# Padding the exponentials' slots a stage earlier, in memory shared with context tiles

## The chip, the cores and the metric

One core of a Trainium2 chip runs the whole program. The metric is the device time of one execution in microseconds, as the median of several runs. TensorE multiplies matrices, VectorE and ScalarE work element by element on SBUF and PSUM, GpSimd (POOL in the rows) on SBUF alone, and SP mostly issues DMA transfers. Each engine takes its own queue of instructions in order, and semaphores join the queues.

## The reference, cut to what matters

The layer has four sublayers, each added to the residual x (16 batches of 56 tokens, 256 wide): a cross-attention over 16 x 1500 context rows with 16 heads of 16, a mixture of experts, a decayed context summary, and a second mixture of experts. The change lies in the first one:

```python
q = transpose(((x @ Wq + bq).reshape(1, B * N, H, hd)) * scale, (0, 2, 1, 3))
kv = (cond @ Wkv + bkv).reshape(1, -1, 2, H, hd)      # all 24000 keys for all 896 tokens
q, k = _fq_sym(q, axis=-1), _fq_sym(k, axis=-1)        # scale = largest |x| / 127, round, scale back
v = _fq_sym(v, axis=2)                                 # one scale per head and column, over all keys
attn = softmax(einsum('bhqd,bhkd->bhqk', q, k), axis=-1)
attn = _fq_unsigned(attn, axis=-1)                     # rounded to 255 steps of the row's largest
out = einsum('bhqk,bhkd->bhqd', attn, v)
```

The softmax needs the largest score of each row first, so the kernel sweeps the keys twice for each head: a first sweep for the maxima, a second for the exponentials and the sums.

## The kernel before, in words

The program is a sequence of stages with a barrier of all engines after each: queries, keys and values, attention, the two expert blocks.

**Keys and values** (`keys_and_values`). The 24000 context rows are taken in 48 groups (NGEN) of 4 tiles of 125 rows. TensorE's loop runs over n up to NGEN + 2: it projects group n to keys and values (`project`, lines 550 and 552, banks psk and psv), turns the parts of group n - 3 into rows (`turn`, line 569, two banks pst) and multiplies the rows of group n - 4 with head 0's queries (`pieces`, line 597, seven blocks of 128 queries for a group, in the two banks ps1). So in the last three passes there are no projections left, and score blocks and transposes alternate. VectorE reads each score block for its maximum (`maximum`, line 658) and gives the bank back by s_free; it also finds the keys' scales, rounds the keys, and takes the largest values (`value_top`, `value_seen`, lines 673 and 684). GpSimd scales the rounded keys (line 803), takes what the first part leaves (line 808), and the low part (line 790); ScalarE makes the first and the middle part (lines 874 and 878), copies turned rows out of the banks (line 846) and stores them. A key is kept as three bf16 parts in this way; the low part of a group has to be there before TensorE turns it. After group 47, GpSimd splits the scales (`scale_parts`) and makes the value scales' maximum over the partitions (`partition_all_reduce`, line 815), VectorE makes v_scale and its inverse (lines 690 and 691), and GpSimd quantises the first chunk of values. After the last maximum VectorE's `head_max` (line 393) combines them, TensorE turns the result into rows, and the stage ends with a barrier.

**Attention** (`attention`). The keys come in 8 chunks of 24 tiles, so there are 192 steps for each head. In a step TensorE makes some two score blocks of the next head's first sweep (line 1194, four banks; the wait for a free one is s1_free at line 1193) and two half blocks of the present head's second sweep (line 1163); ScalarE turns the latter into exponentials in one of eight slots e (line 1429); GpSimd rounds a slot (line 1658); TensorE multiplies rounded and unrounded slots with values (lines 1213 and 1218) some five steps later; VectorE takes the maximum of each first-sweep block (line 1461). Rows 96 to 127 of a slot lie partly beyond the 125 keys of a tile: a constant (OFFSET) has to be there, in the row after the last key, for the sums. VectorE writes it at the start of the stage:

```python
            for i in range(SLOTS):
                dve_done(dve.memset(e[i][3 * QUAD:, :, :], OFFSET))
                dve.sem_inc(pads_ready, 1)
```

`dve_done` and `pool_done` make the engine wait until its own instruction has written. ScalarE waits for pads_ready before it writes the rest of a slot for the first time. GpSimd's own start-up there clears zt and makes head_sel (lines 1674 to 1685).

## Time and profile before

| | |
|---|---|
| Median of 3 runs | 5034.47 us (5031.49 to 5034.72) |
| The profiled execution | 5034.77 us, of which 5032.4 us are the profile's span |
| TensorE busy | 4779.5 us, 95% |
| VectorE busy | 4102.6 us, 82% |
| ScalarE busy | 3918.5 us, 78% |
| GpSimd busy | 3670.1 us, 73% |

A timeline row gives the start in us, the duration in us, the engine (PE TensorE, DVE VectorE, ACT ScalarE; a q behind the name is its queue), the line, the operation, what it writes and reads, and how many instructions were merged; in brackets stands how long the engine was idle before it and what ended that. "PEq L1193" there means the instruction ahead on TensorE's own queue at line 1193, which is a wait for a semaphore. In rows of stretches PEclk is the clock granted to TensorE, as a share of 2.4 GHz. A matmul row's end is modelled, so starts are safer than ends.

### The profile page before, as it was taken

How to read it: one execution, taken by the hardware profiler on the slowest of the kernel's cores; microseconds unless marked ns; L12 is line 12 of the kernel's file. 1: busy time of each engine (PE TensorE's matmuls, PEld its weight loads, DVE VectorE, ACT ScalarE, POOL GpSimd, SP SyncE). 2: the span in 40 equal slices, each digit the busy share in tenths (PEclk: the TensorE clock that was granted, in tenths of full speed). 3: DMA queues.
4: the chain of work that ended last, by engine and by line, in shares of the span. 5: the costliest groups of instructions: out<-in, count | busy, mean ns of one | idle time of the engine just before them, and what ended most of it. 6: DMA issues, size and time to landing. Idle time of an engine off the chain costs nothing. (4 is left out here: it accounts for less than half of the span.)

```text
span 5032.4 us, 167293 instructions
## 1 busy us (share of the span) xinstructions
PE 4779.5 (95%) x53753; PEld 2022.4 (40%) x53753; DVE 4102.6 (82%) x7054; ACT 3918.5 (78%) x6650; POOL 3670.1 (73%) x3907
## 2 busy tenths in 40 slices
PE   4999998999999999999999999999999999887979
PEld 3666653333333333333333333333333333224645
DVE  4888788989989898989898998989898989673242
ACT  0555557999999999999999999999999999881110
POOL 1777776888888888888888888888888888751000
PEclk7999998999999999999999999999999999998989
DMA  2455541111111111111111111111111111432000
GB/s 65 149 156 163 171 137 49 32 30 33 33 30 33 33 30 31 35 31 32 32 32 30 33 33 30 33 34 28 34 32 31 33 33 50 145 105 84 35 1 8
DMA packets 222963, 270.06 MB, mean 54 GB/s; under 512 B 34300, under 2 KB 202900, under 8 KB 221380
## 3 DMA queue, kind: packets, MB, share of 16 engines
q1 hardware_dynamic: 168771, 205.60, 14.6%
q10 hardware_dynamic: 53376, 53.76, 3.4%
q8 instruction: 490, 8.03, 0.7%
q14 instruction: 326, 2.66, 0.2%
HBM read 174.76 MB, written 82.97 MB: 51 GB/s over the span
## 5 line engine op out<-in xcount | busy, mean ns | idle before, releaser
L1429 ACT ACTIVATE e<-ps_sweep,sk 125x448 f32<-125x448 f32 x6144 | 3504.4, 634 | 229.3 <-ACTq L1428 128.7
L1461 DVE TENSOR_REDUCE unit_max<-ps_sweep 128x1 f32<-128x500 f32 x5040 | 3033.4, 670 | 264.6 <-DVEq L1460 238.1
L1658 POOL TENSOR_SCALAR r<-e 125x896 f32<-125x896 f32 x2976 | 2786.0, 952 | 598.8 <-POOLq L1657 535.2
L1163 PE MATMUL ps_sweep<-q,k 54*128 54x448 bf16 x5760 | 1862.8, 354 | 8.0 <-ACT e L1429 1.0
L1218 PE MATMUL ps_av<-e,zt 126*17 126x224 f32 x24576 | 1709.8, 353 | 0.0
L1194 PE MATMUL ps_sweep<-k,q 48*128 48x500 bf16 x5040 | 1555.8, 378 | 23.9 <-PEq L1193 19.7
L1213 PE MATMUL ps_av<-r,vt 125*16 125x224 f16 x12288 | 852.4, 267 | 23.8 <-PEq L1204 13.7
L1194 PEld LDWEIGHTS ps_sweep<-k,q 48*128 48x128 bf16 x5040 | 316.9, 94 | 1065.9 <-issue 1060.7
L1163 PEld LDWEIGHTS ps_sweep<-q,k 54*128 54x128 bf16 x5760 | 529.9, 93 | 516.3 <-issue 404.4
L1218 PEld LDWEIGHTS ps_av<-e,zt 126*17 126x17 f32 x24576 | 627.7, 96 | 0.9 <-issue 0.3
L1213 PEld LDWEIGHTS ps_av<-r,vt 125*16 125x16 f16 x12288 | 300.1, 85 | 717.7 <-issue 717.5
L1817 ACT ACTIVATE gate<-ps_sweep 128x448 f32<-128x448 f32 (+1 forms) x74 | 40.2, 544 | 327.8 <-ACTq L1816 327.8
L658 DVE TENSOR_REDUCE unit_max<-ps_first 128x1 f32<-128x500 f32 x336 | 219.9, 670 | 86.8 <-DVEq L657 85.8
L1757 PE MATMUL ps_sweep<-hT,gu_w 128*128 128x448 f32 (+1 forms) x592 | 257.3, 558 | 3.7 <-PEq L1795 3.7
L552 PE MATMUL ps_k<-wkv,cx 128*125 128x256 f32 x768 | 253.3, 412 | 0.0
L1828 DVE TENSOR_TENSOR weighted<-ps_sweep,gate 128x448 f32<-128x448 f32 (+1 forms) x74 | 46.2, 625 | 242.9 <-DVEq L1827 242.9
L552 PE MATMUL ps_v<-wkv,cx 128*125 128x256 f32 x768 | 233.0, 386 | 0.0
L419 POOL TENSOR_SCALAR vt<-vr 125x192 f16<-125x192 f32 x256 | 227.0, 887 | 0.4 <-POOLq L101 0.4
L830 ACT ACTIVATE vb<-ps_v 125x512 f32<-125x512 f32 x96 | 57.3, 597 | 213.9 <-ACTq L828 213.8
L846 ACT ACTIVATE krows<-ps_krows 128x1000 bf16<-128x1000 bf16 x192 | 184.8, 1007 | 47.7 <-ACTq L845 47.7
L803 POOL TENSOR_TENSOR kq<-kparts,k_scale 125x1024 f32<-125x1024 bf16 x48 | 96.4, 2009 | 111.2 <-POOLq L789 105.8
L413 POOL TENSOR_TENSOR vr<-vr,v_inv 125x192 f32<-125x192 f32 x256 | 156.0, 609 | 10.8 <-issue 10.5
(243 smaller groups left out, 2986.3 us busy)
## 6 DMA issues: line engine op xcount, KB each, us to landing
k_rows<-krows ACTq DMA_DIRECT2D x48, 1000.0 KB, 6.7
k<-k_rows SPq DMA_DIRECT2D x408, 93.8 KB
k<-k_rows SPq DMA_DIRECT2D x120, 281.2 KB
cx<-in_ctxT SPq DMA_DIRECT2D x48, 500.0 KB, 4.2
v_raw<-vb SPq DMA_DIRECT2D x24, 1000.0 KB
vr<-v_raw SPq DMA_DIRECT2D x128, 187.5 KB
cb<-in_ctxT SPq DMA_DIRECT2D x16, 1500.0 KB, 6.5
gu_w<-in_gu SPq DMA_DIRECT2D x5, 1536.0 KB, 10.9
```

The source lines that it names most:

```text
L419: pool_done(pool.tensor_scalar(x[:, tiles, :], vr[:, tiles, :], ROUND, ROUND, ALU.add, ALU.subtract))
L552: last = [pe.matmul(ps[:, i, :], cx[u][:, c, tile], wkv[:, c, lo:lo + DIM], start=(c == 0 and lo > 0), stop=(c == NC - 1)) for ps, lo in h ...
L658: top = dve.tensor_reduce(unit_max[:, b, n:n + 1], ps1[(n * NQB + b) % 2][:, 0:GK], axis=AX.X, op=ALU.max)
L846: copied = act.activation(rows[u][:, :, i * KT:(i + 1) * KT], pst[copied_turns.next()][:, :, 0:KT], ACT.Copy)
L1163: pe.matmul(score_bank(i, g, False)[:, 0:HALF], k2[u][:, i * KT:i * KT + P], q2[y][:, g * HALF:(g + 1) * HALF], start=True, stop=True, til ...
L1194: pe.matmul(ps[:, 0:SB], q1[y][rows, b * QB:(b + 1) * QB], k1[u][rows, at * SB:(at + 1) * SB], start=True, stop=True, tile_position=(ROWS1 ...
L1213: pe.matmul(psav[c:c + HDIM, lo:hi], vt[u][:, i + s, :], words[:, g, 2 * lo:2 * hi:2], start=False, stop=False, skip_group_check=True, til ...
L1218: last = pe.matmul(psav[c:c + WIDE, lo:hi], zt[u][0:ONES_ROW + 1, i + s, :], e[(i + s) % SLOTS][0:ONES_ROW + 1, g, lo:hi], start=False, st ...
L1429: act.activation(e[i % SLOTS][0:KT, g, :], score_bank(i, g, both)[0:KT, 0:HALF], ACT.Exp, scale=sk[u][:, i:i + 1]).then_inc(e_wrote, 1)
L1461: top = dve.tensor_reduce(unit_max[:, b, j * NPIECE + at:j * NPIECE + at + 1], ps[:, 0:SB], axis=AX.X, op=ALU.max)
L1658: pool.tensor_scalar(r[i % SLOTS][:, :, :], e[i % SLOTS][0:KT, :, :], 1.0, HALFWORD, ALU.mult, ALU.add)\
L1757: last = pe.matmul(ps[0:n, 0:HALF], ffn.gu_w[:, x, at:at + n], hT[:, c, g * HALF:(g + 1) * HALF], start=(c == 0), stop=(c == NC - 1))
```

## The change

Four things are done. The eight exponential slots become one tile, e_home, which is allocated before the key stage; in that stage the context tiles cx, the weights wkv, one of the two value buffers and one of the two kq buffers lie in it. The constant rows are written by GpSimd in the key stage, once SP has seen the last store out of that value buffer (home_free), between the last subtraction and the last low part; VectorE's memsets and ScalarE's waits in the attention stage go. From group 44 on the score blocks of the key stage use four banks, two of them the key banks, which are then unused, and TensorE's order in the last three passes is written out: two tiles turned, three blocks, two tiles turned, four blocks. The largest values over the partitions are found by TensorE transposes, a VectorE maximum and TensorE matmuls with the identity instead of GpSimd's all-reduce.

The diff, without declarations of semaphores, unchanged calls and the lines that only rename a bank:

```diff
+SLOTS = 8
-    v_all = sbuf(key_st, "v_all", [KT, DIM])
+    e_home = sbuf(key_st, "e_home", [P, SLOTS, 2, HALF])
...
-        wkv = sbuf(st, "wkv", [P, NC, 2 * DIM])
+        home = e_home[:, :, :, :].rearrange("p s g n -> p (s g n)")
+        cx = [home[:, u * NC * GK:(u + 1) * NC * GK].rearrange("p (c n) -> p c n", c=NC) for u in range(3)]
+        lo = 3 * NC * GK
+        wkv = home[:, lo:lo + NC * 2 * DIM].rearrange("p (c n) -> p c n", c=NC)
+        lo += NC * 2 * DIM
+        vb = [home[0:KT, lo:lo + VGEN * DIM].rearrange("p (h t d) -> p h t d", h=HEADS, d=HDIM),
+              sbuf(st, "vb1", [KT, HEADS, VGEN, HDIM])]
+        lo += VGEN * DIM
+        kq = [home[0:KT, lo:lo + GEN * DIM].rearrange("p (t d) -> p t d", d=DIM), sbuf(st, "kq1", [KT, GEN, DIM])]
...
-        psk = [psum(st, f"ps_k{i}", [KT, 2, DIM]) for i in range(2)]
-        psv = [psum(st, f"ps_v{i}", [KT, 2, DIM]) for i in range(2)]
+        ps_k = [psum(st, f"ps_k{i}", [P, BANK]) for i in range(2)]
+        ps_v = [psum(st, f"ps_v{i}", [P, BANK]) for i in range(2)]
+        psk, psv = ([x[0:KT, :].rearrange("p (t n) -> p t n", n=DIM) for x in banks] for banks in (ps_k, ps_v))
+        tops_turned, turned_tops = ps_v[0][:, 0:NC * KT].rearrange("p (c k) -> p c k", k=KT), ps_v[1][0:KT, 0:DIM]
+        v_most = sbuf(st, "v_most", [P, NC])
+        v_wide = sbuf(st, "v_wide", [P, NC, KT])
...
+        def first_bank(n, b):
+            if n < NGEN - 4:
+                return ps1[(n * NQB + b) % 2]
+            return (ps1[0], ps1[1], ps_k[0], ps_k[1])[((n - NGEN + 4) * NQB + b) % 4]
...
+                    if g == NGEN // 2 - 1:
+                        sp.wait_ge(v_out[1 - g % 2], 16).then_inc(v_out[1 - g % 2], -16)
+                        sp.sem_inc(home_free, 1)
...
+            def turn_tops():
+                pe.wait_ge(v_free, 2).then_inc(v_free, -2)
+                pe.wait_ge(v_amax_ready, 1).then_inc(v_amax_ready, -1)
+                for c in range(NC):
+                    last = pe.transpose(tops_turned[:, c, :], v_amax[:, c * P:(c + 1) * P], ident[0:KT, 0:KT])
+                last.then_inc(v_turned, 1)
+
+            def spread_tops():
+                pe.wait_ge(v_most_ready, 1).then_inc(v_most_ready, -1)
+                for c in range(NC):
+                    last = pe.matmul(turned_tops[:, c * P:(c + 1) * P], v_wide[:, c, :], ident[:, :], start=True, stop=True)
+                last.then_inc(v_all_ready, 1)
+
-            for n in range(NGEN + 3):
+            no_piece = pieces(-1)
+            for n in range(NGEN):
                 piece = pieces(n - 4)
                 for p in range(2):
                     project(n, p, piece)
                     turn(n - 3, 2 * p, piece)
-                if in_stage(n - 3) and batch_of(n - 3) is not None and n - 3 < NGEN - 1:
+                if in_stage(n - 3) and batch_of(n - 3) is not None:
                     turn_scales(batch_of(n - 3))
+            for n in range(NGEN - 3, NGEN):
+                piece = pieces(n - 1)
+                turn(n, 0, no_piece)
+                for b in range(3):
+                    piece(b)
+                turn(n, 2, no_piece)
+                for b in range(3, NQB):
+                    piece(b)
+                if n == NGEN - 2:
+                    turn_tops()
+                if n == NGEN - 1:
+                    spread_tops()
...
+            def largest_values():
+                dve.wait_ge(v_turned, 1).then_inc(v_turned, -1)
+                dve_done(dve.tensor_reduce(v_most[:, :], tops_turned, axis=AX.X, op=ALU.max))
+                dve.tensor_copy(v_wide[:, :, :], v_most[:, :].rearrange("p (c o) -> p c o", o=1).to_broadcast([P, NC, KT]))\
+                   .then_inc(v_most_ready, 1)
...
-                dve_done(dve.tensor_scalar(v_scale[:, :], v_all[:, :], 1.0 / QMAX, TINY, ALU.mult, ALU.max))
+                dve_done(dve.tensor_scalar(v_scale[:, :], turned_tops, 1.0 / QMAX, TINY, ALU.mult, ALU.max))
...
             scaled_keys(2 * NGEN - 1)
+            dve.sem_inc(s_free, 2)
             quantised(2 * NGEN - 1)
...
+                elif n == NGEN - 3:
+                    largest_values()
                 elif n == NGEN - 2:
                     value_scales()
...
-                pool.tensor_tensor(r4, q4, part(0, n), ALU.subtract).then_inc(rest_ready, 1)
+                left = pool.tensor_tensor(r4, q4, part(0, n), ALU.subtract)
                 if n < NGEN - 1:
+                    left.then_inc(rest_ready, 1)
                     scale_parts(n)
+                else:
+                    pool_done(left)
+                    pool.sem_inc(rest_ready, 1)
+            pool.wait_ge(home_free, 1).then_inc(home_free, -1)
+            for i in range(SLOTS):
+                pool_done(pool.memset(e_home[3 * QUAD:, i, :, :], OFFSET))
             low_part(NGEN - 1)
             scale_parts(NGEN - 1)
             pool.sem_inc(scales_ready, 1)
-            pool.wait_ge(v_amax_ready, 1).then_inc(v_amax_ready, -1)
-            pool.partition_all_reduce(v_all[:, :], v_amax[:, :], KT, bass.bass_isa.ReduceOp.absmax)\
-                .then_inc(v_all_ready, 1)
             pool.wait_ge(v_inv_ready, 1).then_inc(v_inv_ready, -1)
...
-        e = [sbuf(st, f"e{i}", [P, 2, HALF]) for i in range(SLOTS)]
+        e = [e_home[:, i, :, :] for i in range(SLOTS)]
...
-                if pads:
-                    act.wait_ge(pads_ready, 1).then_inc(pads_ready, -1)
...
-            for i in range(SLOTS):
-                dve_done(dve.memset(e[i][3 * QUAD:, :, :], OFFSET))
-                dve.sem_inc(pads_ready, 1)
```

## Rows read from the trace of the kernel before

**Rows 1.** Busy time of each engine by stretches, with granted clock and DMA

```profile
core 0: us, PE busy (x) PEld busy (x) DVE busy (x) ACT busy (x) POOL busy (x), PEclk, DMA share, GB/s
700.00:720.00 20.00, 20.00 (x116) 13.24 (x114) 15.93 (x29) 11.34 (x13) 16.50 (x15) 1.00 0.40 126
...
740.00:760.00 20.00, 13.18 (x74) 6.77 (x71) 12.02 (x16) 8.30 (x9) 5.71 (x6) 0.50 0.43 135
...
780.00:800.00 20.00, 10.13 (x52) 3.29 (x56) 14.73 (x27) 7.21 (x13) 7.97 (x16) 0.50 0.12 31
...
820.00:840.00 20.00, 19.91 (x269) 7.07 (x258) 18.38 (x33) 19.02 (x34) 16.24 (x19) 1.00 0.21 44
```

**Rows 2.** VectorE's timeline, start of attention: start, duration, instruction, [idle before <-releaser]

```profile
780.71 0.81 DVE L1635 MEMSET e<- 32x896 f32 x1 [1.75 <-PEq L77]
...
789.49 0.81 DVE L1635 MEMSET e<- 32x896 f32 x1 [0.45 <-DVEq L97]
...
790.88 5.35 DVE L1461 TENSOR_REDUCE unit_max<-ps_sweep 128x1 f32<-128x500 f32 x9
```

**Rows 3.** TensorE's timeline at the start of attention

```profile
781.02 0.57 PE L1194 MATMUL ps_sweep<-k,q 48*128 48x500 bf16 x1 [3.46 <-PEq L1193]
...
791.70 0.57 PE L1194 MATMUL ps_sweep<-k,q 48*128 48x500 bf16 x1 [8.52 <-PEq L1193]
...
797.48 0.41 PE L1213 MATMUL ps_av<-r,vt 125*16 125x224 f16 x4
...
802.80 0.37 PE L1194 MATMUL ps_sweep<-k,q 48*128 48x500 bf16 x1
```

**Rows 4.** ScalarE's timeline at the start of attention

```profile
792.65 2.98 ACT L1429 ACTIVATE e<-ps_sweep,sk 125x448 f32<-125x448 f32 x5 [8.37 <-ACTq L1428]
```

**Rows 5.** GpSimd's timeline over the end of the key stage and after

```profile
739.69 2.12 POOL L808 TENSOR_TENSOR krest<-kq,kparts 125x1024 f32<-125x1024 f32 x1 [0.24 <-POOLq L807]
752.26 2.13 POOL L790 TENSOR_TENSOR kparts<-krest,kparts 125x1024 bf16<-125x1024 f32 x1 [10.45 <-POOLq L789]
...
762.94 1.16 POOL L815 PARTITION_ALL_REDUCE v_all<-v_amax  x1 [6.26 <-issue]
...
784.61 0.39 POOL L1685 TENSOR_SCALAR_AFFINE_SELECT head_sel<-head_sel 16x256 f32<-16x256 f32 x1 [0.16 <-POOLq L101]
792.14 0.94 POOL L1658 TENSOR_SCALAR r<-e 125x896 f32<-125x896 f32 x1 [7.14 <-POOLq L1657]
```

**Rows 6.** ScalarE's timeline in the key stage's end

```profile
751.04 1.05 ACT L878 ACTIVATE kparts<-krest 125x1024 bf16<-125x1024 f32 x1
```

**Rows 7.** TensorE's timeline in the key stage's end

```profile
748.48 0.57 PE L597 MATMUL ps_first<-krows,q 48*128 48x500 bf16 x1 [2.92 <-PEq L596]
748.99 1.02 PE L569 MATMUL ps_krows<-ident_b,kparts 125*128 125x125 bf16 x8
749.94 1.01 PE L597 MATMUL ps_first<-krows,q 48*128 48x500 bf16 x2
```

**Rows 8.** VectorE's timeline in the key stage's end

```profile
747.65 1.26 DVE L658 TENSOR_REDUCE unit_max<-ps_first 128x1 f32<-128x500 f32 x2 [0.44 <-DVEq L657]
...
764.45 0.29 DVE L690 TENSOR_SCALAR v_scale<-v_all 125x256 f32<-125x256 f32 x1 [0.45 <-DVEq L689]
765.24 1.75 DVE L691 RECIPROCAL v_inv<-v_scale 125x256 f32<-125x256 f32 x1 [0.50 <-DVEq L97]
...
773.10 0.50 DVE L393 TENSOR_REDUCE run_max<-unit_max 128x7 f32<-128x336 f32 x1 [0.44 <-DVEq L751]
```

**Rows 9.** The same view as rows 1, of line 1163 alone (PE, PEld, clock)

```profile
792.00:802.00 10.00, 5.36 (x11) 0.94 (x11) 0.50 0.00 0
804.00:814.00 10.00, 5.50 (x18) 1.58 (x17) 1.00 0.01 3
```

**Rows 10.** SP's own queue in the timeline, 690 to 830 us

```profile
708.90 26.58 SPq L528 DMA_DIRECT2D v_raw<-vb  x2
```

**Rows 11.** Groups of instructions by line and form: one of GpSimd's memsets

```profile
L1962 POOL MEMSET sel<- 16x896 f32 x1 | 1.0, 980 | 0.0
```

More of the change, by code:

```diff
@@ L434, in keys_and_values @@
         ones = sbuf(st, "k_ones", [PARTS, KT], bf16)
-        cx = [sbuf(st, f"cx{u}", [P, NC, GK]) for u in range(3)]
-        vb = [sbuf(st, f"vb{b}", [KT, HEADS, VGEN, HDIM]) for b in range(2)]
-        kq = [sbuf(st, f"kq{u}", [KT, GEN, DIM]) for u in range(2)]
         rest = [sbuf(st, f"krest{u}", [KT, GEN, DIM]) for u in range(2)]
@@ L532, in sp_program @@
                     load_first_chunk()
-            for b in range(2):
-                sp.wait_ge(v_out[b], 16).then_inc(v_out[b], -16)
+            sp.wait_ge(v_out[1], 16).then_inc(v_out[1], -16)
         def pe_program():
@@ L596, in piece @@
                     pe.wait_ge(s_free, 1).then_inc(s_free, -1)
-                    pe.matmul(ps1[(n * NQB + b) % 2][:, 0:GK], q0[:, b * QB:(b + 1) * QB],
+                    pe.matmul(first_bank(n, b)[:, 0:GK], q0[:, b * QB:(b + 1) * QB],
                               rows[n % 2][0:HROWS, DIM // P, :], start=True, stop=True, tile_position=(0, 0))\
@@ L1416, in act_program, with scores @@
         def act_program():
-            def scores(i, u, v_used, both, pads):
+            def scores(i, u, v_used, both):
                 if i == 0:
@@ L1441, in chunk @@
                     for i in range(CT):
-                        scores(i, u, not head_start or finished is not None, h1 is None,
-                               head_start and finished is None and i < SLOTS)
+                        scores(i, u, not head_start or finished is not None, h1 is None)
                         if head_start and finished is not None and i == LAG - 2:
```

12 lines of the change are left out of this document (5 added, 7 removed).

## The prediction

> **What bounds the kernel now.** I read the busy time by stretches first, to find the stage that the edit touches [rows 1]. Up to 720 us and from 820 us on TensorE is busy all the time at its full clock level. Between them lies a valley: the projections are over, only the last four groups of key blocks (44 to 47) remain to be turned, scored and reduced, then the attention stage starts. There the granted clock is 0.50, the 1.2 GHz level, and TensorE works 10 to 13 us of each 20. Nothing outside the valley is edited except a wait on ScalarE that only counts in it, so the question is how much of the valley goes.
>
> Its right end is the start of attention. VectorE's timeline [rows 2] shows eight memsets of 0.81 us with gaps of 0.45, from 780.71 to 790.3, and its first score maximum only at 790.88. TensorE's timeline [rows 3] shows what that does: score blocks from 781.02, then 8.52 us idle until 791.70, put down to the queue entry before line 1194's matmul: it waits for a free score bank, all four being full until VectorE reads one. ScalarE is idle for 8.37 us up to 792.65 [rows 4], because the score blocks that it needs stand behind that wait in TensorE's queue.
>
> Its left end is the end of the key stage. GpSimd's timeline [rows 5] has a hole of 10.45 us: after the subtraction at 739.69 (ends 741.81) it waits until 752.26 for ScalarE's middle part of group 47, which runs at 751.04 [rows 6]. ScalarE gets to it late because two copies of group 46 go ahead of it, and the second of these needs a transpose that TensorE starts at 748.99 only: TensorE stood 2.92 us ahead of 748.48 [rows 7], its next score block lacking a bank, while VectorE did the value maxima and came back to scores at 747.65 [rows 8]. From there the chain runs over group 47 to the head's maximum at 773.10 [rows 8], and everything up to the start of attention follows from that.
>
> **The change, part by part.** *The pads leave VectorE at the start of attention.* Eight memsets and the ScalarE wait go; what is left ahead of the first maximum is four small additions, which now run before the first score block is there. That block starts at 781.02 and takes 0.57, its maximum about 0.7 (1.26 for two, the second overlapping the first [rows 8]), so the first bank is free near 782.4, before TensorE asks for a fifth one at 783.2, where the hole began. So the hole of 8.52 us goes whole: **8.5 us**. What is late next? GpSimd ends its own start-up with the row at 784.61, at 785.0, and its first two roundings (0.94 each, 792.14 in the old run) then end near 787.1; the first sums, at 797.48 before, would want them at 797.48 - 8.5 = 789.0. Two us of cover, so no loss. Then the clock: in the old run it is back at the upper level by 802.80, where the score matmul has fallen from 0.57 to 0.37 us [rows 3]. At the low level 11 score matmuls of line 1163 are done in 10 us, at the high one 18 [rows 9], so one us more or less at the low level is worth 1 - 11/18 = 0.39 us. I take the return at the same place in the work; 4 us either way are 1.6 us, for the range.
>
> *The pads arrive on GpSimd, between the subtraction of group 47 and its low part.* Their wait for the shared memory costs nothing: it is raised on SP's queue right behind the last store of values, issued by 735.5 [rows 10], and what it waits for is the store before, issued at 708.90. Now the price: no 32x896 f32 memset on GpSimd stands in the trace. One with the same elements a partition and half the partitions, 16x896, takes 0.98 [rows 11]. Below, 0.81 as on VectorE; above, 1.86, the subtraction's 2.12 for 1024 elements cut to 896. I take 0.98, the nearest in shape, with 0.16 us between two, as ahead of the row at 784.61. Eight cost 9.1 us, from 742.0 to 751.1. Behind them on GpSimd stands the low part of group 47, and behind that TensorE's transposes of group 47. The old cover was the 10.45 us hole; the new order shortens it, see next, so the memsets now lie on the path.
>
> *Four banks and the new order.* After the projections TensorE turns two tiles, does three score blocks, turns two, does four; before, it wove single blocks between. With four credits it no longer stands behind VectorE's value maxima. So two tiles of group 46 are turned by about 741.7, right behind the low part of 46, ScalarE's middle part of 47 comes at 742.8 instead of 751.04, and GpSimd could go on at 744. It is at its memsets until 751.1. The path from there, by the durations of the rows: low part 2.13, to 753.3; two sets of eight transposes, 0.96 from one to the next (1.02 each, still the low clock), to 755.2; three score blocks at 0.50, to 756.7; two sets more, to 758.7. The fourth block of group 46 is written at 759.3 and VectorE takes four maxima at 0.60, to 761.8; 0.45 on come the value scales, 0.29, a gap of 0.5 and 1.75, to 764.8; then seven maxima of group 47, with TensorE ahead by its four banks, at 0.60 to 769.0, and 0.4 to the head's maximum: 769.3 against 773.10. The shift rows, copies, stores of scales, table loads and the barrier come behind it in the same order, so **3.8 us** less. The two credits that VectorE hands out after the last keys cost one queue entry.
>
> *Value scales.* GpSimd's all-reduce goes. With the 6.26 us ahead of it that the trace gives to nothing, it lasted until 764.10 [rows 5], and VectorE used it at 764.45, 0.45 after its own last maximum: it was hardly late. In its place come two transposes, one reduction, one copy and two matmuls, an estimate of 0.9, 0.4, 0.4 and 0.9 us from blocks of such size in these rows. The first three fall into VectorE's wait for group 46 (about 751 to 755.9), the last behind group 46's last block while VectorE still has maxima to do. Taken at **nothing**; if they are late, up to 1 us lost, and if the all-reduce held the old run, 0.4 gained.
>
> **Sum.** 8.5 + 3.8 = 12.3 us. The profiled execution took 5034.77 us (span 5032.4), so 5022.5; it stands 0.3 us above the median of 5034.47, against which I say **5022.2 us**. About 0.2%, 10.1 us, is what a measurement of this kernel can tell from no change; so 5024.4 is the border.
>
> **Rivals.** *GpSimd's memsets are the new bound.* At 1.86 us each, eight take 16.2 us, 7.1 more than assumed, the head's maximum falls at 776.4, later than now, and what is left is 8.5 - 3.3 = 5.2: 5029.3; from 1.25 us a piece on, the gain is under the border. The 16x896 row speaks against it, the few kinds of memset on GpSimd for it. Chance 0.15. The Trainium skill, GPSIMD Engine Reference, section Performance versus the Vector engine, has GpSimd about half as fast as VectorE in elementwise work (1.96 times, on a two-input addition); by that rule a memset here would take an estimated 1.59 us and the time would be some 5027. The 16x896 row, 1.2 times VectorE's 0.81, does not bear it out for a memset.
>
> *The hole at the start of attention closes only in part.* GpSimd's roundings hold TensorE for 3 us of the 8.5, or the clock returns 8 us later in the work (3.1 us): about 5025.3. For it: the hole had given every other engine 8 us to get ready. Against it: the two us of cover above. Chance 0.11.
>
> *The memory is what costs.* All eight slots are now one tile in a place that other tiles had. Each of the 16 x 192 = 3072 attention steps writes a slot on ScalarE and reads it on GpSimd and TensorE. A price of 4 ns a step eats the gain; at 8 ns, 24.6 us more, the time is 5046.8. Against it: spacing, shapes and engines are as before, and no row shows that the place of a slot matters. Chance 0.05.
>
> That the pads were not what TensorE waited for can hardly be, as VectorE's queue is in order; it is a part of the second rival.
>
> **How the numbers follow.** The forecast gets 0.69. It goes down by 1.5 (memsets at 0.81), 1.6 (clock), 1 (scatter of the runs) and as much again if the clock is up for a part of the valley: 5016.5. Upwards the range takes in the first two rivals, to 5029. Faster by over 0.2%: the forecast, 0.69. Within: the first two rivals, 0.26. Slower: 0.05.
>
> **What would show it.** Right: no memset on VectorE behind the barrier, its first maximum within 2 us of TensorE's first block, no TensorE hole over 2 us there; eight GpSimd memsets of about 1 us, then the low part of 47 at once, TensorE idle ahead of the transposes of 47, the barrier some 4 us earlier, and an attention of unchanged length from its tenth step on. Wrong: memsets over 1.25 us; a hole before the first sums; or steps that are slower all through attention, which would mean the memory.

## The result and the profile after

| | median, us | lowest to highest | runs |
|---|---|---|---|
| before | 5034.60 | 5028.07 to 5035.86 | 6 |
| after | 5013.81 | 5009.35 to 5016.97 | 6 |
| after / before | 0.9961 | 95% interval 0.9948 to 0.9973 | |

The change gains 20.8 us, by the interval 14 to 26, where 12.3 were forecast. The profiled execution of after took 5015.38 us, with a span of 5013.5; against that of before the span is 18.9 us shorter. The median lies below the range on record. One run of the kernel with a third buffer, below, took 12727 us at a mean clock of 0.31; it was disturbed and is left out of that kernel's median.

The busy time by stretches, with the columns of [rows 1], shows what is left of the valley:

```profile
740.00:760.00 20.00, 14.95 (x82) 8.40 (x83) 14.27 (x19) 9.34 (x11) 12.75 (x15) 0.50 0.47 138
760.00:780.00 20.00, 11.61 (x53) 5.02 (x52) 13.99 (x32) 8.66 (x14) 6.14 (x15) 0.50 0.44 138
780.00:800.00 20.00, 19.73 (x219) 6.55 (x217) 17.10 (x30) 16.35 (x29) 16.23 (x19) 0.83 0.02 5
800.00:820.00 20.00, 19.80 (x259) 7.10 (x256) 18.70 (x33) 18.60 (x33) 16.61 (x19) 1.00 0.20 43
```

From 780 to 800 us TensorE is busy for 19.73 us instead of 10.13 [rows 1], and the granted clock, 0.50 there before, is back within that stretch (0.83 on its average).

**The start of attention.** VectorE's timeline there:

```profile
775.44 0.18 DVE L1690 TENSOR_TENSOR fold<-ident 128x16 f32<-128x16 f32 x1 [1.39 <-PEq L78]
...
775.70 0.17 DVE L1692 TENSOR_TENSOR fold_z<-ident 128x16 f32<-128x16 f32 x1
776.69 5.36 DVE L1515 TENSOR_REDUCE unit_max<-ps_sweep 128x1 f32<-128x500 f32 x9 [0.82 <-DVEq L1514]
```

The eight memsets of [rows 2] are gone, the four small additions are over by 775.87, and the first maximum waits 0.82 us for its score block, no longer the block for it. TensorE's timeline, where line 1251 holds the score matmul of [rows 3], and line 1270 the first sums:

```profile
775.97 0.57 PE L1251 MATMUL ps_sweep<-k,q 48*128 48x500 bf16 x1 [3.32 <-PEq L1250]
...
777.63 0.57 PE L1251 MATMUL ps_sweep<-k,q 48*128 48x500 bf16 x1
...
783.30 0.41 PE L1270 MATMUL ps_av<-r,vt 125*16 125x224 f16 x4
...
787.13 0.28 PE L1270 MATMUL ps_av<-r,vt 125*16 125x224 f16 x4
```

The fifth block starts 1.66 us after the first; before it was 10.68 (781.02 to 791.70 [rows 3]). No idle time stands in front of it. The same four sum matmuls fall from 0.41 to 0.28 us by 787.13, which marks the upper clock level.

**The end of the key stage.** GpSimd's timeline, with the eight memsets between the two parts of group 47 (two of the eight are shown):

```profile
739.97 2.12 POOL L863 TENSOR_TENSOR krest<-kq,kparts 125x1024 f32<-125x1024 f32 x1
742.42 0.84 POOL L872 MEMSET e_home<- 32x896 f32 x1 [0.33 <-POOLq L870]
...
749.37 0.84 POOL L872 MEMSET e_home<- 32x896 f32 x1 [0.15 <-POOLq L102]
750.49 2.12 POOL L845 TENSOR_TENSOR kparts<-krest,kparts 125x1024 bf16<-125x1024 f32 x1 [0.28 <-POOLq L844]
...
780.22 3.65 POOL L1709 TENSOR_SCALAR r<-e_home 125x896 f32<-125x896 f32 x4 [0.29 <-POOLq L1708]
```

A memset takes 0.84 us, and the low part of 47 runs at 750.49 where before it ran at 752.26 [rows 5]. ScalarE and TensorE around it:

```profile
743.64 1.06 ACT L937 ACTIVATE kparts<-krest 125x1024 bf16<-125x1024 f32 x1
...
752.91 1.84 PE L588 MATMUL ps_krows<-ident_b,kparts 125*128 125x125 bf16 x16 [3.98 <-PEq L586]
```

ScalarE's middle part of 47, at 751.04 before [rows 6], comes at 743.64; TensorE then idles 3.98 us until GpSimd has the low part. VectorE's timeline, from the spreading of the value maxima to the head's maximum:

```profile
750.94 1.81 DVE L737 COPY v_wide<-v_most 128x250 f32<-128x250 f32 x1
755.42 1.26 DVE L704 TENSOR_REDUCE unit_max<-ps_k 128x1 f32<-128x500 f32 x2 [2.66 <-DVEq L703]
...
761.81 0.42 DVE L742 TENSOR_SCALAR v_scale<-ps_v 125x256 f32<-125x256 f32 x1 [0.80 <-DVEq L741]
...
768.61 0.50 DVE L394 TENSOR_REDUCE run_max<-unit_max 128x7 f32<-128x336 f32 x1 [0.44 <-DVEq L806]
```

768.61 answers to 773.10 [rows 8].

**The same marks on both traces.** SP loads value rows 128 times. The first load stands early in the key stage (at 530.83 before, 529.94 after), the second is the first thing behind the barrier, the third comes within the first attention steps. SP's own queue, of before and then of after, second and third load:

```profile
780.05 0.25 SPq L379 DMA_DIRECT2D vr<-v_raw  x1
...
821.38 0.27 SPq L379 DMA_DIRECT2D vr<-v_raw  x1
```

```profile
775.00 0.25 SPq L380 DMA_DIRECT2D vr<-v_raw  x1
...
806.72 0.27 SPq L380 DMA_DIRECT2D vr<-v_raw  x1
```

So after is 5.05 us ahead at the barrier and 14.66 at the third load. From there to the last load the two run alike (3636.83 us before, 3636.90 after), and the end, from the last load on, gives another 4.3 (574.19 against 569.88).

The first load is no fixed mark, though. GpSimd's subtraction of group 42 lies ahead of everything that the new order touches; it begins 143.95 us behind the first load before, and 145.41 after. Its row in before, then in after:

```profile
674.78 2.13 POOL L808 TENSOR_TENSOR krest<-kq,kparts 125x1024 f32<-125x1024 f32 x1
```

```profile
675.35 2.13 POOL L863 TENSOR_TENSOR krest<-e_home,kparts 125x1024 f32<-125x1024 f32 x1
```

In all eleven traces of kernels with the shared memory it begins 145.2 to 145.4 us behind the first load, in the three without it 143.8 to 144.0. So what the valley gives is counted from this subtraction; after's trace comes to it 0.6 late. Against the forecast:

| part | on record, us | these two traces, us |
|---|---|---|
| up to the subtraction of group 42 | 0 | -0.6 |
| from there to the head's maximum | 3.8 | 5.1 |
| head's maximum to the barrier | 0 | 0.6 |
| barrier to the first sums (17.43 before, 8.30 after) | 8.5 | 9.1 |
| first sums to the third load (the clock) | 0 | 0.5 |
| the valley, sum of these four | 12.3 | 15.2 |
| from the third load to the end | 0 | 4.2 |

### The profile page after: what moved, and what is told of

Read it like the earlier page. It is cut to its first block and busy times, and to the rows that moved or that the text cites. A ratio compares the mean times of both kernels' runs of the same rounds, so it can differ in the third digit from the quotient of the medians.

```text
span 5013.5 us, 167294 instructions
## 1 busy us (share of the span) xinstructions
PE 4772.9 (95%) x53759; PEld 2021.5 (40%) x53759; DVE 4098.5 (82%) x7048; ACT 3914.2 (78%) x6650; POOL 3674.2 (73%) x3914
## 3 DMA queue, kind: packets, MB, share of 16 engines
q14 instruction: 325, 2.66, 0.2%
## 5 line engine op out<-in xcount | busy, mean ns | idle before, releaser
L1484 ACT ACTIVATE e_home<-ps_sweep,sk 125x448 f32<-125x448 f32 x6144 | 3500.7, 633 | 220.2 <-ACTq L1483 116.7
L1709 POOL TENSOR_SCALAR r<-e_home 125x896 f32<-125x896 f32 x2976 | 2783.7, 950 | 587.3 <-POOLq L1708 524.2
L1275 PE MATMUL ps_av<-e_home,zt 126*17 126x224 f32 x24576 | 1706.7, 353 | 1.0 <-issue 0.9
L1275 PEld LDWEIGHTS ps_av<-e_home,zt 126*17 126x17 f32 x24576 | 626.8, 96 | 2.9 <-issue 2.3
L571 PE MATMUL ps_k<-e_home 128*125 128x256 f32 x768 | 253.4, 412 | 0.0
L571 PE MATMUL ps_v<-e_home 128*125 128x256 f32 x768 | 233.8, 387 | 0.0
L571 PEld LDWEIGHTS ps_v<-e_home 128*125 128x125 f32 x768 | 147.7, 192 | 23.2
L1808 PEld LDWEIGHTS ps_sweep<-hT,gu_w 128*128 128x128 f32 (+1 forms) x592 | 112.5, 194 | 88.9 <-issue 84.5
```

What stands on the lines that cost most here:

```text
L571: last = [pe.matmul(ps[:, i, :], cx[u][:, c, tile], wkv[:, c, lo:lo + DIM], start=(c == 0 and lo > 0), stop=(c == NC - 1)) for ps, lo in h ...
L1275: last = pe.matmul(psav[c:c + WIDE, lo:hi], zt[u][0:ONES_ROW + 1, i + s, :], e[(i + s) % SLOTS][0:ONES_ROW + 1, g, lo:hi], start=False, st ...
L1484: act.activation(e[i % SLOTS][0:KT, g, :], score_bank(i, g, both)[0:KT, 0:HALF], ACT.Exp, scale=sk[u][:, i:i + 1]).then_inc(e_wrote, 1)
L1709: pool.tensor_scalar(r[i % SLOTS][:, :, :], e[i % SLOTS][0:KT, :, :], 1.0, HALFWORD, ALU.mult, ALU.add)\
L1808: last = pe.matmul(ps[0:n, 0:HALF], ffn.gu_w[:, x, at:at + n], hT[:, c, g * HALF:(g + 1) * HALF], start=(c == 0), stop=(c == NC - 1))
```

## The experiments

They had to settle which part of the change gives what, and where the us outside the valley come from: from the valley after all, from the shared memory, or from how an execution happens to go. Each kernel was timed beside runs of before on the same chip; the ratios are to those. Two marks are quoted for each: the key stage (first to second load; 249.2 us in before's trace, 245.1 in after's) and the start of attention (second to third load; 41.3 and 31.7). As the first load stands 1.5 us earlier against the work where the memory is shared, such a kernel's key stage reads 1.5 us too long against that of before; among each other they compare as they are.

### Both kernels again

No edit.

> The kernel before, once more. Theory A (the change acts between 727 and 806 us only, where the two profiles differ by 14.7 us; the other 4 to 6 us of the 20 are TensorE's clock falling at other places of the last head and of the experts from execution to execution): the same time within 3 us of the kernel before, the second load of values again near 821.4 us, and from the load at 4458 us to the end of the span a time that differs by 2 us or more from the 574.2 us of the first profile. Theory B (an attention that starts earlier, or its new place in memory, makes the end of the kernel faster each time): 574 us there again, with the clock dip at 4513 to 4520 us in the same place.

> The changed kernel, once more. Theory A: second load of values again near 806.3 us; from the load at 4443.6 us to the end not the 569.9 us of the first profile but anything from 567 to 575; time 12 to 21 us below the kernel before. Theory B: 570 us again, and 18 to 22 us below.

Before against itself: 1.0003 [0.9994, 1.0012], 5033.67 against 5033.45. After: 5015.35, ratio 0.996 [0.9947, 0.9972], which is 18.1 us. Its second trace repeats the first: key stage 244.9, start of attention 31.7; before's second trace has 249.4 and 41.3, all of it 12.7 us later on the trace's clock (first load at 543.51). The valley's gain, from the subtraction of group 42 to the third load, holds from trace to trace within 0.3 us: 15.2 and 15.5. Over all runs here (97 of before, 11 of after) the medians are 5032.8 and 5015.2: 17.6 us, so some 2.3 us more than the valley gives. Of the sign that theory A asked for at the end, a time from the last load on that changes by 2 us or more, after has it (567.0 against 569.9), before has not (572.8 against 574.2).

### The shared memory alone

```diff
--- before
+e_home = sbuf(key_st, "e_home", [P, SLOTS, 2, HALF])
...
-wkv = sbuf(st, "wkv", [P, NC, 2 * DIM])
+wkv = home[:, lo:lo + NC * 2 * DIM].rearrange("p (c n) -> p c n", c=NC)
...
-e = [sbuf(st, f"e{i}", [P, 2, HALF]) for i in range(SLOTS)]
+e = [e_home[:, i, :, :] for i in range(SLOTS)]
```

> The kernel before with the shared memory alone: slots in e_home, context tiles, weights, one value buffer and one kq buffer inside it, the pads still VectorE's at the start of attention, two banks, the old order, the all-reduce. Theory C (the new place in memory gives the 1 to 6 us that all changed kernels so far show beyond the valley): 3 to 5 us below the kernel before, all of it from the last load of values on, the valley unchanged within 0.5 us. Theory A (TensorE's clock alone): within 1.5 us of the kernel before.

5032.11 against 5031.68, ratio 1.0002 [0.9993, 1.0011]. Where the slots lie is worth nothing, neither a gain nor the loss that the third rival priced, and theory C falls: the valley, from the subtraction of group 42 on, takes 146.8 us, 146.6 and 146.8 in the two traces of before. All attention steps together took 3635.7 us in its trace, 3634.7 to 3636.8 in the two of before.

### Memory and early pads, without the new order

```diff
--- before, with e_home as above
+pool.wait_ge(home_free, 1).then_inc(home_free, -1)
+for i in range(SLOTS):
+    pool_done(pool.memset(e_home[3 * QUAD:, i, :, :], OFFSET))
 low_part(NGEN - 1)
...
-for i in range(SLOTS):
-    dve_done(dve.memset(e[i][3 * QUAD:, :, :], OFFSET))
-    dve.sem_inc(pads_ready, 1)
```

> Only the shared memory and the early pads: two banks, the old order, GpSimd's all-reduce as before. Both theories: GpSimd's eight memsets of 0.84 us (7.9 with the gaps) fit into its old hole of 10.45 us ahead of the low part, so the barrier stays within 0.7 us of 780.0 and the first sums come 9.1 us earlier; second load of values near 811.8 us. Theory A: 9 to 10 us below the kernel before, give or take 3. Theory B (memory, or an earlier start): 13 to 15 us below.

5020.89, ratio 0.9974 [0.9963, 0.9984]: 12.6 us. GpSimd's timeline:

```profile
750.17 0.84 POOL L826 MEMSET e_home<- 32x896 f32 x1 [0.33 <-POOLq L824]
...
757.12 0.84 POOL L826 MEMSET e_home<- 32x896 f32 x1 [0.15 <-POOLq L102]
760.32 2.12 POOL L799 TENSOR_TENSOR kparts<-krest,kparts 125x1024 bf16<-125x1024 f32 x1 [2.36 <-POOLq L798]
```

In the old order the memsets lie wholly in the hole of [rows 5]: the low part still waits 2.36 us after the last of them, so the key stage gains nothing (250.7, and from the subtraction of group 42 to the barrier 105.4 us against 105.3 and 105.5). Start of attention: 33.2, 8.1 less than before. The clock came back two sum steps later in the work than after's, hence 33.2 and not 31.7. The median is within theory A's range and just short of theory B's.

### The pads back on VectorE

```diff
--- after
-pool.wait_ge(home_free, 1).then_inc(home_free, -1)
-for i in range(SLOTS):
-    pool_done(pool.memset(e_home[3 * QUAD:, i, :, :], OFFSET))
 low_part(NGEN - 1)
...
+for i in range(SLOTS):
+    dve_done(dve.memset(e[i][3 * QUAD:, :, :], OFFSET))
+    dve.sem_inc(pads_ready, 1)
```

> The changed kernel with the pads written by VectorE at the start of attention again, with ScalarE's waits, slots still in the shared memory. Without GpSimd's memsets in the path (8.1 us of them), the low part of group 47 comes near 745, TensorE no longer waits 4 us ahead of the transposes of 47, and the barrier is 8 to 9 us earlier than before (near 771.4); the hole of 8.5 us at the start of attention is back. Second load of values near 812.7 us. Theory A: 8 to 10 us below the kernel before, give or take 3. Theory B by memory: 13 to 15 below; theory B by the earlier start: 10 to 12.

5026.15, ratio 0.9982 [0.9973, 0.9991]: 7.3 us, in theory A's range and in neither of theory B's. TensorE's timeline has the hole again, and GpSimd's shows the path without memsets:

```profile
783.55 0.57 PE L1247 MATMUL ps_sweep<-k,q 48*128 48x500 bf16 x1 [8.51 <-PEq L1246]
...
789.34 0.41 PE L1266 MATMUL ps_av<-r,vt 125*16 125x224 f16 x4
```

```profile
744.58 2.12 POOL L844 TENSOR_TENSOR kparts<-krest,kparts 125x1024 bf16<-125x1024 f32 x1 [2.79 <-POOLq L843]
```

From the barrier (771.91) to the first sums it is 17.43 us, to the digit what before took; after takes 8.30. So the pads on VectorE cost 9.13 us there. The key stage is 242.2, shorter than after's by 2.8: that is what after's memsets cost it.

### The memsets behind the scale parts

```diff
--- after
-pool.wait_ge(home_free, 1).then_inc(home_free, -1)
-for i in range(SLOTS):
-    pool_done(pool.memset(e_home[3 * QUAD:, i, :, :], OFFSET))
 low_part(NGEN - 1)
 scale_parts(NGEN - 1)
 pool.sem_inc(scales_ready, 1)
+pool.wait_ge(home_free, 1).then_inc(home_free, -1)
+for i in range(SLOTS):
+    pool_done(pool.memset(e_home[3 * QUAD:, i, :, :], OFFSET))
```

> The changed kernel with GpSimd's eight memsets behind the low part and the scale parts of group 47 instead of ahead of them. If the memsets lie on the path of the key stage (theory A), the low part of 47 starts near 745 us instead of 750.5, TensorE's wait of 4 us ahead of the transposes of 47 is gone, the memsets fall into GpSimd's wait for the value scales, and the barrier comes 3 to 4 us earlier than the changed kernel's, near 771.5; 3 to 4 us less in all, some 22 below the kernel before. If ScalarE's middle part or VectorE's value maxima bound the path as much as the memsets do, under 1 us.

5011.41 (5010.41 to 5015.72, 5 runs), ratio 0.996 [0.9947, 0.9972]. GpSimd's timeline, then TensorE's transposes of group 47, two tiles in a row:

```profile
746.35 2.12 POOL L845 TENSOR_TENSOR kparts<-krest,kparts 125x1024 bf16<-125x1024 f32 x1 [2.78 <-POOLq L844]
...
758.05 0.84 POOL L875 MEMSET e_home<- 32x896 f32 x1 [0.15 <-POOLq L102]
763.41 0.59 POOL L414 TENSOR_TENSOR vr<-vr,v_inv 125x192 f32<-125x192 f32 x1 [4.53 <-POOLq L412]
```

```profile
750.19 1.89 PE L588 MATMUL ps_krows<-ident_b,kparts 125*128 125x125 bf16 x16
...
755.02 1.88 PE L588 MATMUL ps_krows<-ident_b,kparts 125*128 125x125 bf16 x16 [1.59 <-PEq L586]
```

The last memset ends at 758.89 and GpSimd still waits 4.53 us for its next work, so they are free here. The key stage is 242.4, 2.7 less than after's, short of the 3 to 4 expected, and level with the kernel that has no memsets there at all; the start of attention is 31.3, like after's. Counted from the first load, GpSimd's low part comes 5.8 us earlier than in after, and the first transposes of 47 4.4, but the second only 2.7: they wait 1.59 us, and ScalarE, which has to empty their banks, is late. Its timeline, and from the view of the line that stores the key rows the time from the issue at 742.67 to its landing (the smallest, middle and largest of that one issue):

```profile
742.67 0.37 ACTq L913 DMA_DIRECT2D k_rows<-krows  x1
...
753.87 1.90 ACT L905 ACTIVATE krows<-ps_krows 128x1000 bf16<-128x1000 bf16 x2 [5.90 <-ACTq L904]
```

```profile
DMA to landing us min/median/max: 10.9/10.9/10.9
```

The buffer that ScalarE copies into still holds group 45, and its store lands at 753.6. That is what is late next, once the memsets are off the path; the next kernel takes it away.

### A third buffer for the key rows

```diff
--- the kernel before this one
+rows.append(home[:, 0:NBLK * GK // 2].bitcast(bf16).rearrange("p (b n) -> p b n", n=GK))
+rows_of = lambda n: 2 if n == NGEN - 1 else n % 2
...
-    if i == 0 and n >= 2:
+    if i == 0 and n >= 2 and u < 2:
         act.wait_ge(rows_out[u], 16).then_inc(rows_out[u], -16)
...
-for i in range(SLOTS):
+for i in range(3, SLOTS):
     pool_done(pool.memset(e_home[3 * QUAD:, i, :, :], OFFSET))
...
     whole_values(vt0, half)
+pool.wait_ge(last_out, 16).then_inc(last_out, -16)
+for i in range(3):
+    pool_done(pool.memset(e_home[3 * QUAD:, i, :, :], OFFSET))
```

> The kernel with the memsets behind the scale parts, with a third buffer for the key rows of group 47 (in the memory of context tiles that the projections have left), so that ScalarE's copies of group 47 no longer wait for the store of group 45; the pads of the three slots that this buffer covers are written behind the value rows. If that store (issued at 742.67, landed 10.9 us later, the copy at 753.87 right behind it) is what holds the key stage once the memsets are off the path: ScalarE copies group 47 from about 751.3, the 1.59 us wait ahead of TensorE's second transposes of 47 goes, the key stage falls from 242.4 by 2 to 3 us, to about 239.9, the start of attention stays at 31.3 to 31.7, and the median is some 2.5 below the 5011.4 of that kernel. If VectorE's queue (value maxima, score maxima, scales) or another engine holds it, the key stage stays within 0.5 of 242.4 and so does the time. If the three late memsets (3 us on GpSimd behind the value rows) are later than the rest, the barrier stands at their end, and the key stage gains less than 2.

5014.36 over five runs, before 5032.83, ratio 0.9956 [0.9943, 0.997]. The store did hold the copies: ScalarE's copies of 47 come 2.3 us earlier, counted from the first load, and the wait ahead of TensorE's second transposes is gone. But the key stage is 242.1, only 0.3 shorter. ScalarE's row, then VectorE's and GpSimd's timelines:

```profile
750.82 1.90 ACT L911 ACTIVATE e_home<-ps_krows 128x1000 bf16<-128x1000 bf16 x2 [3.41 <-ACTq L910]
```

```profile
765.40 0.50 DVE L394 TENSOR_REDUCE run_max<-unit_max 128x7 f32<-128x336 f32 x1 [0.44 <-DVEq L809]
...
766.37 0.67 DVE L397 TENSOR_SCALAR shift<-shift 128x7 f32<-128x7 f32 x1
767.19 0.85 DVE L400 CAST shift_parts<-shift 128x7 bf16<-128x7 f32 x1
```

```profile
766.17 0.84 POOL L885 MEMSET e_home<- 32x896 f32 x1 [0.15 <-POOLq L102]
767.17 0.84 POOL L885 MEMSET e_home<- 32x896 f32 x1 [0.15 <-POOLq L102]
```

The head's maximum is 1.5 us earlier, counted in the same way. Then two operations of VectorE on 7 elements, 0.17 and 0.18 us each in after, take 0.67 and 0.85 beside GpSimd's late memsets: they end at 767.04 and 768.04, the memsets at 767.01 and 768.01. These 1.2 us give the gain back. So none of the expectations held in full. The key stage stays within 0.5 of 242.4, as was said for the case that another engine holds it; but the store was a bound, and what takes its gain back is not the end of the memsets at the barrier, but VectorE's chain, stretched beside them.

### The value scales by GpSimd's all-reduce again

```diff
--- after
-turn_tops()
-spread_tops()
-largest_values()
...
+pool.partition_all_reduce(v_all[:, :], v_amax[:, :], KT, bass.bass_isa.ReduceOp.absmax)\
+    .then_inc(v_all_ready, 1)
```

> The changed kernel with GpSimd's all-reduce in place of TensorE's transposes and matmuls and VectorE's maximum and copy. The all-reduce starts when GpSimd's scale parts end (755.0 in the changed kernel's profile). If it costs the 7.4 us from there that the old trace spans, VectorE gets the scales at 762.5 instead of 761.8 and the barrier comes 0.5 to 1 us later; if only its recorded 1.2 us count, the barrier stays within 0.3 us. Total within 2 us of the changed kernel either way.

5017.87 (5016.57 to 5019.37), ratio 0.9971 [0.9959, 0.9982]. GpSimd's timeline, then VectorE's:

```profile
761.02 1.16 POOL L850 PARTITION_ALL_REDUCE v_all<-v_amax  x1 [6.29 <-issue]
771.61 0.58 POOL L415 TENSOR_TENSOR vr<-vr,v_inv 125x192 f32<-125x192 f32 x1 [9.44 <-issue]
```

```profile
762.32 0.29 DVE L717 TENSOR_SCALAR v_scale<-v_all 125x256 f32<-125x256 f32 x1 [1.49 <-DVEq L716]
...
769.05 0.50 DVE L395 TENSOR_REDUCE run_max<-unit_max 128x7 f32<-128x336 f32 x1 [0.44 <-DVEq L779]
...
771.63 0.61 DVE L407 COPY shift_parts<-shift_parts 128x14 bf16<-128x14 bf16 x1
```

VectorE now waits 1.49 us for the scales instead of 0.80, and the head's maximum, counted from the first load, is 0.6 later than after's. GpSimd, late with the value rows, then works beside the copy of the shift parts, which takes 0.61 us where after's takes 0.18. Counted from the first load, the barrier is 1.2 us later than in after. So the all-reduce does cost the 7.4 us, and the new way to the scales gains about 1.2 us, of which half shows only behind the head's maximum. The median stands 2.7 above after's 5015.2, more than the 2 that were expected.

### A wait put back, in three sizes

```diff
--- after (N = 4, 8, 12; slots written more often than needed)
+for i in range(N):
+    dve_done(dve.memset(e[i % SLOTS][3 * QUAD:, :, :], OFFSET))
 for u in range(2):
     dve.sem_inc(cb_free[u], 1)
 dve.sem_inc(s1_free, 4)
```

> The changed kernel with four more memsets (0.81 us and a gap of 0.45 each, 5.0 us) on VectorE at the start of attention, ahead of every credit that it gives, so that the whole attention starts 5.0 us later. In the valley this leaves 14.3 - 5.0 = 9.3 us of gain. Theory A (the further 4 us come from where TensorE's clock falls in the last head and the experts, and that shifts with the time at which these are reached): a total that is 6 to 14 us below, with the further part between 5 less and 0, not the same for the three delays. Theory B (a lasting effect of the change itself on the later stages): 13 to 14 below, 4 more than the valley gives, in all three delays.

> As the run with four, with eight memsets, 10.0 us: the valley leaves 4.3 us of gain. Theory A: 1 to 9 us below the kernel before, the further part differing from that of the other delays. Theory B: 8 to 9 us below.

> As the run with four, with twelve memsets, 15.1 us, which puts the start of attention where it was before: the valley leaves nothing (0.8 us lost). Theory A: between 4 us below and 3 above; the same as the kernel before if the place of the clock's falls goes by the time since the start. Theory B: 3 to 4 us below.

Ratios 0.9976 [0.9965, 0.9986], 0.9988 [0.9979, 0.9997] and 0.9994 [0.9986, 1.0003]. The start of attention grew by 3.8, 9.1 and 13.2 us over after's 31.7; the medians, 5019.40, 5025.22 and 5029.00, lie 4.2, 10.0 and 13.8 above after's 5015.2. A wait there costs what the trace shows there, and within 1 us nothing elsewhere. The delays do not part the two theories: 12.5, 6.7 and 2.9 us below before lie in theory A's wide ranges, and miss theory B's by 0.5, 1.3 and 0.1.

### The same from the other side

```diff
--- before (four slots' pads are written twice)
+for i in range(4):
+    dve_done(dve.memset(e[i][3 * QUAD:, :, :], OFFSET))
 for i in range(SLOTS):
     dve_done(dve.memset(e[i][3 * QUAD:, :, :], OFFSET))
```

> The kernel before with four more memsets of VectorE ahead of its eight at the start of attention, 5.0 us. Both theories: TensorE's hole grows from 8.5 to 13.5 us and the second load of values comes 5 us later. Theory A: the total is 1 to 8 us above the kernel before, as the clock's falls of the last stages move. Theory C, and any that makes the later stages indifferent to the time at which they are reached: 4.5 to 5.5 above.

5037.27 against 5031.68, ratio 1.0009 [1.0, 1.0017]: 5.6 us. The start of attention grew by 5.7, from 41.3 to 47.0. The total is within theory A's 1 to 8 and 0.1 above theory C's 5.5.

### What is left over outside the valley

For each kernel, in us: the change of the valley (from the subtraction of group 42 to the third load, against the mean of 146.7 in the two traces of before); the change of the median against before on the same chip; the rest; the time at the low clock level in a run, which is 2 x (1 - mean granted clock) x span, averaged over the runs (271.5 for before); and what the clock makes of the rest: the change of that time outside the valley, at 0.39 us each [rows 9].

| kernel | valley | median | rest | low level | rest by the clock |
|---|---|---|---|---|---|
| after (again) | -15.4 | -18.1 | -2.7 | 245 | -3.8 |
| memsets behind the scale parts | -18.2 | -20.5 | -2.3 | 242 | -3.3 |
| third buffer for the key rows | -18.5 | -18.5 | 0.0 | 253 | 0.6 |
| all-reduce again | -13.5 | -13.8 | -0.3 | 256 | 0.6 |
| wait of 4 memsets | -11.6 | -12.5 | -0.9 | 251 | -2.7 |
| wait of 8 | -6.2 | -6.7 | -0.5 | 259 | -0.7 |
| wait of 12 | -2.2 | -2.9 | -0.7 | 259 | -2.3 |
| memory and pads alone | -8.1 | -12.6 | -4.5 | 257 | -3.1 |
| pads back on VectorE | -7.5 | -7.3 | 0.2 | 264 | -0.3 |
| memory alone | 0.1 | 0.4 | 0.3 | 272 | 0.1 |
| before and 4 memsets | 5.9 | 5.6 | -0.3 | 275 | -1.4 |

The rest goes with the clock, within 1.8 us in every row, though most rests are themselves no larger than that. After's eleven runs spend 29.1 us less at the low level than before's, and the valley holds 17.1 of them (54.6 us in both of after's traces, 71.7 in both of before's). The other 12.0, at 0.39 us each, are 4.7 us, against 2.3 to 2.7 left over. That the clock does carry such time is seen within one kernel: over the 91 runs of before beside the experiments, whose mean clock ranges from 0.970 to 0.976, the time rises by 0.32 us for each us more at the low level (correlation 0.79). It is seen in the traces, too: in all 14, of all kernels, the time from the last load to the end ranges from 565.1 to 574.2 us, the time at the low level in it from 92.9 to 116.6, and the first rises by 0.37 us for each us of the second (correlation 0.97).

Two of the kernels have nearly the same valley, -18.2 and -18.5. Their medians stand 3.0 us apart (2.0 when each is taken against before on its own chip), with 10 us at the low level between them: 3.9 at 0.39.

Where it lies in the first pair of traces is the end of the last head. The busy time by stretches of before, and of after some five us earlier in the work:

```profile
4510.00:4520.00 10.00, 8.44 (x80) 2.44 (x84) 7.57 (x11) 5.67 (x11) 4.58 (x3) 0.66 0.01 2
```

```profile
4491.00:4501.00 10.00, 8.93 (x127) 3.14 (x126) 8.50 (x11) 9.02 (x17) 7.26 (x5) 1.00 0.00 1
```

In before the clock is 0.66 over these ten us (1.00 in the ten before and behind them), and TensorE gets 80 matmuls done there; in after it stays at 1.00, with 127. Set against each other exponential by exponential, before is 13.6 us behind after at 4509.9 and 17.5 at 4521.1. But this is no property of the kernel: in the 88 us behind the last load, before with four more memsets spends 3.4 us at the low level (before 17.1 and 13.7, after 10.2 and 2.9), with none of the change in it, and the kernel with the all-reduce 20.5. Why the runs of after have less of it on the whole stays open.

## Why the prediction was wrong, by its steps

**The step that failed** is the frame: "Nothing outside the valley is edited ..., so the question is how much of the valley goes", with "1 (scatter of the runs)" for all the rest in the range. The steps of attention did stay as they were, but the parts with little work for TensorE, at the end above all, change their clock from run to run, and on the average between the two kernels, without an edit. What lies outside the valley came to 5.5 us in the medians compared (20.8 less 15.3 in the mean of the two pairs of traces), where the range had 1. Of these, 2.3 stand in all runs of both kernels (17.6 less 15.3). The other 3.2 are how the six runs of each fell, and did not come again: after 5013.81 there and 5015.2 over all runs, before 5034.60 and 5032.8. With the valley alone at its measured 15.3, the time is some 5019.2, inside the range, and with the 17.6 of all runs 5016.9, still just inside. The working had the price, 0.39 us for each us at the low level, but used it only for the clock's return at the start of attention.

**Inside the valley** the forecast is 3.0 us short, of the 8.5 by which the medians passed it (the range had 5.7 on that side). Four terms all missed the same way: the key stage by 1.3, the way from the head's maximum to the barrier by 0.6, the hole by 0.6, the clock by 0.5.

**The hole** was right in mechanism, and 0.6 too small: 9.1 us, not 8.5, shown by the pads put back. The idle time in TensorE's row counts from a matmul's modelled end; the distance of the starts (10.68 before, 1.66 after) gives 9.0 and needs no end. The cover that was named behind it held: four roundings run from 780.22 on, and the first sums come at 783.30 with none to wait for.

**The clock** came back one sum step earlier in the work, worth 0.5; forecast at the same place. It lies within the 1.6 that the range had for it.

**The memsets on GpSimd** took 0.84 us, not the 0.98 of the 16x896 row: 8 x 0.99 with the gaps is 7.9 us instead of 9.1. Twice the partitions cost nothing; the end chosen from below, VectorE's 0.81, was the right one. The trace of before held better rows than the 16x896 one: GpSimd's own start-up in attention clears 128x24 f32 in 0.14 us and 128x408 in 0.44, which by a straight line is 0.82 for 896. Counted from the subtraction of group 42, the memsets began 0.2 earlier than forecast and ended 1.5 earlier, and the low part behind them came 1.2 earlier, which is most of the 1.3 at the head's maximum. The first rival falls with it. The rule of the Trainium skill that was weighed there (GPSIMD Engine Reference, Performance versus the Vector engine), 1.96 times VectorE, does not hold for a memset: 0.84 against 0.81 is 1.04 times. The same page, section Engine selection, calls one-input work on GpSimd roughly line-rate; a memset has no input at all, and its rows lie near to that.

**"So the memsets now lie on the path"**: true for a part only. In the working they hold the low part of 47 back from 744 to 751.1, and taken out of the way they do free 5.8 us there; but the barrier comes only 2.7 earlier, as both the kernel without them and the one with them behind the scale parts show. What covers the rest is the store of group 45's key rows, which lands at 753.6 in the latter and holds ScalarE's copies of 47. The working followed engines alone and did not ask when that buffer comes free.

**Four banks and the new order** did what was said: middle part at 743.64 (742.8 forecast), low part at 750.49 (751.1), scales at 761.81 (762.3), head's maximum at 768.61 (769.3); after's trace stands 0.6 late in all four. From the subtraction of group 42 to the barrier the kernel without the new order gains nothing, and those with it and without the memsets on the path 8.2 and 8.5; banks, order and the new way to the value scales were not tried apart there, save that the last is worth some 1.2.

**The value scales**, taken at nothing with at most 0.4 to gain, gave 1.2: 0.6 at the scales, where the all-reduce is the later of the two, and about 0.6 behind the head's maximum, which the working had as unchanged "in the same order". In before GpSimd is late with the value rows, too, until 778.21. That all-reduce stands behind 6.29 us that no instruction accounts for. The Trainium skill, GPSIMD Engine Reference, Instruction dispatch, has the first call of a freshly loaded routine of GpSimd cost about 6 us without an instruction in the profile; the rows, 6.26 before [rows 5] and 6.29 here, agree in size. That the all-reduce is such a first call no run here shows.

**The other rivals.** The hole closing only in part and a price of the memory for each step both fall: the first by the rows of the start, the second by the kernel with the memory alone.

## What to carry to other kernels

Work that only prepares memory can move to an engine and a time where it waits for nothing, but look for the place: ahead of that engine's last urgent result the same eight memsets cost 2.7 us, behind it none, and beside a chain of short operations of VectorE two of them cost 1.2. Take the worth of a hole from start to start of the work on either side. Count from a mark that stands still against the work: the first load, a DMA issue, moved by 1.5 us in every kernel with the shared memory. And where a kernel has stretches in which TensorE's clock drops, give the range the scatter of all those stretches, priced from rows at both levels, not only that of the stretch that is edited.

The lowest median is that of the kernel with the memsets behind the scale parts: 5011.4, against 5015.2 for after and 5014.4 with the third buffer. Of the 3.8 us by which it leads after, the valley carries 2.8. Against the third buffer its valley is 0.3 longer, so that lead is the clock's or scatter, and no better kernel.

## What was not expected of the hardware

Short operations of VectorE stretch beside GpSimd. The spreading of the value maxima took 1.81 us in after, with the low part on GpSimd from 750.49 to 752.61. The same copy on VectorE's timelines of the pads put back, where GpSimd has nothing to do at that time, and of the memsets behind the scale parts, where a memset runs from 752.09 to 752.93:

```profile
750.62 0.29 DVE L736 COPY v_wide<-v_most 128x250 f32<-128x250 f32 x1
```

```profile
752.41 0.67 DVE L737 COPY v_wide<-v_most 128x250 f32<-128x250 f32 x1
```

The copies of after and of the kernel with late memsets end at 752.75 and 753.08, some 0.15 us behind GpSimd's instruction; the shift's two operations and its copy above end within 0.05 of it. The kernel before has it, too: its operation of line 400, on 7 elements, runs for 0.49 us from 774.71 and ends 0.03 behind GpSimd's value rows, where after's takes 0.17. The maxima keep their 0.68 or 1.25 us beside the same memsets. The Trainium skill, GPSIMD Engine Reference, Key points, says that GpSimd shares its SBUF interfaces with VectorE and contends with some of its instructions; the trace agrees, and shows up to 1.5 us more, as if the operation waited the other instruction out; no run here tries it by itself. It cost nothing in after, where VectorE had 2.66 us to wait behind it, 0.4 in the kernel with the all-reduce and 1.2 in the one with the third buffer.
